# Recurrent block: value products as steps of their own, and the additions to the mixed inputs on VectorE

### Which function is being tuned?

```python
xa = _ln(x, ln1_w, ln1_b)
sx = jnp.concatenate([state[:, 1:2] - xa[:, :1], xa[:, :-1] - xa[:, 1:]], axis=1)
xxx = jnp.tanh((xa + sx * maa_x) @ maa_w1).reshape(b, l, 5, DM)
xxx = jnp.einsum('blfd,fde->blfe', xxx, maa_w2)
xm = xa[:, :, None] + sx[:, :, None] * (maa_stack + xxx)
xk, xw, xv, xr, xg = (xm[:, :, j] for j in range(5))
...
def step(s, rkvw):
    r_t, k_t, v_t, w_t = rkvw
    a = k_t[..., :, None] * v_t[..., None, :]
    out = jnp.einsum('bhi,bhij->bhj', r_t, u * a + s)
    s = a + w_t[..., :, None] * s
    return (s, out)
_, out = jax.lax.scan(step, s0, rkvw)
...
og = ((og - m) / jnp.sqrt(va + 1e-05)).reshape(b, l, e) * gn_w + gn_b
x1 = x + og * g @ Wo.T
```

### Which lines change?

It reorders the slot table; it takes the three VectorE operations that prepare the output of a sequence (the products of the values with `usum`, and their sum) out of the scan's TURNED step into steps `own0` and `own1`; and it moves the ten additions of `xa` to the mixed inputs per turn from GpSimd to VectorE, behind the evictions of the mixing products.

```diff
     SLOTS_OF = [
-        [("e", "fv0"), ("p", "x2")],
-        [("e", "fv1"), ("p", "stats"), ("l", "v0x")],
-        [("l", "u"), ("l", "v0y"), ("l", "ut"), ("p", "whiten")],
-        [("p", "n1"), ("l", "g0x"), ("f", "gn_mean"), ("p", "shift"), ("l", "v1")],
-        [("f", "gn_var"), ("f", "gn_div"), ("l", "g0y"), ("l", "g1x"), ("l", "g1y")],
-        [("p", "h"), ("f", "gate")],
-        [("p", "a0")],
-        [("f", "o0"), ("p", "a1")],
-        [("f", "o1"), ("p", "td"), ("p", "sum3")],
-        [("f", "stats"), ("p", "k0x"), ("p", "k0y")],
-        [("f", "whiten"), ("p", "w"), ("p", "k1x")],
-        [("p", "k1y"), ("p", "sum2"), ("f", "n2")],
-        [("p", "m4"), ("p", "r0")],
-        [("p", "r1"), ("p", "first")],
-        [("f", "shift"), ("f", "fk0"), ("f", "fr0"), ("p", "uk")],
-        [("f", "fk1"), ("f", "fr1")],
+        [("e", "fv0"), ("p", "x2"), ("l", "v0x")],
+        [("e", "fv1"), ("p", "stats")],
+        [("l", "u"), ("l", "v0y"), ("l", "ut")],
+        [("p", "whiten"), ("f", "gn_mean"), ("p", "n1"), ("l", "v1"), ("l", "g0x"), ("f", "gn_var"), ("p", "shift")],
+        [("f", "gn_div"), ("l", "g0y"), ("l", "g1x"), ("l", "g1y"), ("f", "gate")],
+        [("p", "h"), ("l", "own0"), ("p", "a0")],
+        [],
+        [("p", "a1")],
+        [("f", "o0"), ("f", "o1")],
+        [("p", "td"), ("p", "sum3"), ("p", "k0x"), ("f", "stats")],
+        [("p", "sum2"), ("p", "w"), ("p", "k0y"), ("p", "k1x")],
+        [("f", "whiten"), ("p", "k1y"), ("f", "n2")],
+        [("p", "m4"), ("p", "r0"), ("l", "own1")],
+        [("f", "shift"), ("p", "r1"), ("p", "first")],
+        [("p", "uk"), ("f", "fk0")],
+        [("f", "fk1"), ("f", "fr0"), ("f", "fr1")],
     ]
...
         @block.vector
...
+            def xm_sums(i, s):
+                for name, h in {"a0": SUMMED[0:2], "a1": SUMMED[2:4], "sum3": SUMMED[4:6], "sum2": SUMMED[6:8], "m4": SUMMED[8:10]}[s]:
+                    j = int(name[1])
+                    dve.wait_ge(*(m4_half(i, 1) if (name, h) == ("m4", 0) else R_.out(i, name, h)))
+                    part = xm[j][:, 2 * h:2 * h + 2, :].rearrange("p k (g t) -> p (k g) t", g=G)
+                    nc.vector.tensor_tensor(part, part, xT[0][:, 2 * h:2 * h + 2, :, 1:T + 1].rearrange("p k g t -> p (k g) t"), ALU.add)\
+                        .then_inc(*xm_ready.up())
...
                     ins.then_inc(*R_.emptied["dve"].up(G))
+                    xm_sums(i, s)
+                elif s in ("sum3", "sum2"):
+                    xm_sums(i, s)
                 elif s[0] == "a":
...
                         ins.then_inc(*R_.emptied["dve"].up())
+                    xm_sums(i, s)
...
+                elif s[:3] == "own":
+                    g = int(s[3])
...
+                    if (i + -1).exists():
+                        dve.wait_ge(*R_.full(i + -1, "gn", 1))
+                    dve.wait_ge(*R_.out(i, max("ut", "v", key=lambda name: R_.at[(name, 1)]), 1))
+                    own = o[:, g, :].rearrange("p (n e j) -> p n e j", e=2, j=HD)
+                    nc.vector.tensor_tensor(own, of_heads(v_pad), sums(0), ALU.mult).then_inc(*own_ready.up())
+                    dve.wait_ge(*v_moved[g](i, 16))
+                    nc.vector.tensor_tensor(of_heads(v_last), of_heads(v_last), sums(1), ALU.mult).then_inc(*last_ready.up())
+                    dve.wait_ge(*own_ready(i, g + 1))
+                    dve.wait_ge(*last_ready(i, 2 * g + 1))
+                    nc.vector.tensor_tensor(own, own, of_heads(v_last), ALU.add).then_inc(*last_ready.up())
...
                 elif k == TURNED:
-                    if g == 0:
-                        if (i + -1).exists():
-                            dve.wait_ge(*R_.full(i + -1, "gn", 1))
-                        dve.wait_ge(*R_.out(i, "ut", 1))
...
-                    own = o[:, g, :].rearrange("p (n e j) -> p n e j", e=2, j=HD)
-                    nc.vector.tensor_tensor(own, of_heads(v_pad), sums(0), ALU.mult).then_inc(*own_ready.up())
-                    dve.wait_ge(*v_moved[g](i, 16))
-                    nc.vector.tensor_tensor(of_heads(v_last), of_heads(v_last), sums(1), ALU.mult).then_inc(*last_ready.up())
-                    dve.wait_ge(*own_ready(i, g + 1))
-                    dve.wait_ge(*last_ready(i, 2 * g + 1))
-                    nc.vector.tensor_tensor(own, own, of_heads(v_last), ALU.add).then_inc(*last_ready.up())
                     dve.wait_ge(*last_ready(i, 2 * g + 2))
                     dve.wait_ge(*S_.full(i, "s", g, k))
                     nc.vector.tensor_tensor(o[:, g, :], o[:, g, :], pS[:, 1, :], ALU.add).then_inc(*S_.emptied["dve"].up())
...
         @block.gpsimd
...
-                elif s in ("a0", "a1", "sum3", "sum2", "m4"):
-                    for name, h in {"a0": SUMMED[0:2], "a1": SUMMED[2:4], "sum3": SUMMED[4:6], "sum2": SUMMED[6:8], "m4": SUMMED[8:10]}[s]:
-                        j = int(name[1])
-                        pool.wait_ge(*(m4_half(i, 1) if (name, h) == ("m4", 0) else R_.out(i, name, h)))
-                        part = xm[j][:, 2 * h:2 * h + 2, :].rearrange("p k (g t) -> p (k g) t", g=G)
-                        nc.gpsimd.tensor_tensor(part, part, xT[0][:, 2 * h:2 * h + 2, :, 1:T + 1].rearrange("p k g t -> p (k g) t"), ALU.add)\
-                            .then_inc(*xm_ready.up())
```

More of the change, by code:

```diff
@@ L779, in fills @@
         name = {"gate": "gn"}.get(step, step)
-        if step[-1] == "x" or step in ("sum3", "sum2", "x2", "stats", "whiten", "shift", "uk", "first") or step[:3] == "gn_":
+        if step[-1] == "x" or step in ("sum3", "sum2", "x2", "stats", "whiten", "shift", "uk", "first", "own0", "own1") or step[:3] == "gn_":
             return []
@@ L1225, in project @@
             def project(i, par, s):
-                if s in ("sum3", "sum2"):
+                if s in ("sum3", "sum2", "own0", "own1"):
                     return
@@ L1578, in mix @@
                 return ins
+            def xm_sums(i, s):
[5 more added lines that the diff above has]
+                        .then_inc(*xm_ready.up())
             def project(i, par, s):
-                if s[-1] == "x" or s in ("sum3", "sum2"):
+                if s[-1] == "x":
                     return
@@ L1626, in project, with of_heads, sums @@
                     nc.vector.scalar_tensor_tensor(out=gate, in0=gate, scalar=1.0, in1=bank, op0=ALU.add, op1=ALU.mult).then_inc(*R_.emptied["dve"].up())
+                elif s[:3] == "own":
+                    g = int(s[3])
+                    def of_heads(tile):
+                        return tile[:, g, :, :].rearrange("p n (z j) -> p n z j", j=HD)[:, :, 0:3:2, :]
+                    def sums(which):
+                        return usum[:, g, which, :].rearrange("p (n e) -> p n e", e=2).unsqueeze(3).to_broadcast([P, NH // 2, 2, HD])
+                    if (i + -1).exists():
[8 more added lines that the diff above has]
+                    nc.vector.tensor_tensor(own, own, of_heads(v_last), ALU.add).then_inc(*last_ready.up())
                 elif s == "uk":
```

### What does the profiler show before the change?

The page is one execution under the profiler, slowest core; times in us unless marked ns, Lnnn a source line. Parts: engine busy times, 40 slices in busy tenths (PEclk is TensorE's granted clock), DMA queues, the critical chain, the costliest instruction groups (busy, mean ns, idle before and its releaser), DMA issues. The chain is left out here.

```text
span 4250.3 us, 78494 instructions
## 1 busy us (share of the span) xinstructions
PE 3984.5 (94%) x30176; PEld 2504.9 (59%) x30176; DVE 2213.1 (52%) x2705; ACT 1505.8 (35%) x2622; POOL 1416.7 (33%) x1178
## 2 busy tenths in 40 slices
PE   6999999996989999999999999986999999999998
PEld 5666666664666666666666666654545545545443
DVE  3666666663356666666666665325434434434420
ACT  2555555554233334443433443211322312222220
POOL 2333333342254555555555454102211211211210
PEclk8999999998999999999999999998999999999999
DMA  3221222212320001000001101133010110110100
GB/s 102 80 78 63 80 71 78 67 59 97 118 75 30 30 31 40 30 30 30 30 33 40 35 32 62 69 111 122 5 41 3 39 41 1 41 41 1 41 10 10
DMA packets 123612, 211.97 MB, mean 50 GB/s; under 512 B 19296, under 2 KB 39776, under 8 KB 121760
## 3 DMA queue, kind: packets, MB, share of 16 engines
q1 hardware_dynamic: 120736, 200.80, 13.7%
q10 hardware_dynamic: 2560, 6.29, 0.4%
HBM read 125.24 MB, written 67.11 MB: 45 GB/s over the span
## 5 line engine op out<-in xcount | busy, mean ns | idle before, releaser
L2116 PE MATMUL c_pR<-c_proj_w,c_fcT 128*128 128x512 f32 x1024 | 460.0, 597 | 7.2 <-PEq L1963 3.3
L2056 PE MATMUL c_pR<-s_Wfr,c_fc_w 128*128 128x512 f32 x1024 | 456.6, 596 | 6.5 <-issue 2.4
L718 POOL TENSOR_TENSOR a_S<-a_S,a_negmax 128x2048 f32<-128x2048 f32 x64 | 231.1, 3610 | 488.2 <-DVE a_negmax L652 488.2
L1642 DVE COPY_PREDICATED b_A<-b_mask,b_pS 128x2048 f32<-128x2048 uint32 x96 | 304.5, 3172 | 155.3 <-PE b_pS L1316 154.8
L1812 POOL TENSOR_TENSOR b_R<-b_R,b_Wh 128x512 f32<-128x512 f32 x192 | 221.8, 1155 | 446.3 <-PE b_pS L1316 446.3
L2056 PEld LDWEIGHTS c_pR<-s_Wfr,c_fc_w 128*128 128x128 f32 x1024 | 191.1, 190 | 245.6 <-issue 240.9
L2116 PEld LDWEIGHTS c_pR<-c_proj_w,c_fcT 128*128 128x128 f32 x1024 | 189.2, 190 | 235.3 <-issue 224.1
L2126 ACT ACTIVATE c_fcT<-c_pR,s_vec 128x512 f32<-128x512 f32 x128 | 88.0, 688 | 608.5 <-PE c_pR L2056 579.7
L2253 POOL TENSOR_TENSOR c_S<-c_S,c_negmax 128x1024 f32<-128x1024 f32 x64 | 121.4, 1897 | 523.4 <-DVE c_negmax L2199 523.4
L2227 DVE TENSOR_TENSOR c_res<-c_res,c_pR 128x512 f32<-128x512 f32 x128 | 88.0, 688 | 398.1 <-PE c_pR L2116 373.2
L1316 PEld LDWEIGHTS b_pS<-b_R,b_kT 32*128 32x128 f32 x6144 | 203.6, 196 | 128.8 <-issue 105.9
(11 more groups left out here) (262 smaller groups left out, 7808.6 us busy)
## 6 DMA issues: line engine op xcount, KB each, us to landing
a_c<-ctx SPq DMA_DIRECT2D x16, 512.0 KB, 3.8
a_x<-x SPq DMA_DIRECT2D x16, 512.0 KB, 4.8
a_kexp<-a_kT SPq DMA_DIRECT2D x512, 16.0 KB, 1.8
mid_cT<-a_cT SPq DMA_DIRECT2D x16, 512.0 KB, 2.7
a_xl<-x SPq DMA_DIRECT2D x32, 256.0 KB, 2.7
a_cl<-ctx SPq DMA_DIRECT2D x32, 256.0 KB, 3.1
mid_x<-a_xl SPq DMA_DIRECT2D x32, 256.0 KB, 3.1
mid_wy<-a_wy SPq DMA_DIRECT2D x32, 256.0 KB, 2.1
```

What stands on the lines that cost most here:

```text
L718: nc.gpsimd.tensor_tensor(S[n % 2][:, :, :], S[n % 2][:, :, :], negmax[n % 2][:, :].unsqueeze(2).to_broadcast([P, RH, T]), ALU.add)\
L1642: nc.vector.copy_predicated(A[:, :, :].rearrange("p q (n two h) -> p q n two h", two=2, h=h)[:, :, :, 1, :], masks[h][:, :].bitcast(U32).r ...
L2056: mm = nc.tensor.matmul(bank, w[:, c, at * P:at * P + P], src[:, c, :], start=(c == 0), stop=(c == KC - 1))
L2116: mm = nc.tensor.matmul(bank, fcT[part % 2][:, m, g * T:g * T + T], proj_w[:, KC * part + m, :], start=(m == 0), stop=(m == KC - 1))
```

### How long did it take before?

| | before |
|---|---|
| median of 3 runs | 4258.7 us |
| the profiled execution: time, span | 4252.37 us, 4250.3 us |
| PE busy | 3984.5 us (94%) |
| DVE busy | 2213.1 us (52%) |
| ACT busy | 1505.8 us (35%) |
| POOL busy | 1416.7 us (33%) |
| L1770 POOL, the additions to the mixed inputs | 160 of 1350 ns, 212.4 us |
| L1642 DVE, the predicated copies of the scores | 96 of 3172 ns, 304.5 us |
| granted TensorE clock, mean | 0.976 |

### What did the forecast say?

The prediction took TensorE as the bound, 185.80 of 200 us busy. Gains of 3.9 + 2 + 1.7, about 7.6 us a turn, less costs left net 3.9 us in 14 turns, 55 us: 4204 us, range 4165 to 4246.

### Did it help?

The kernel now needs 1.3% less time.

The changed kernel takes 4203.01 us (median of 4 runs, 4199.36 to 4207.19), the kernel before 4258.03 us beside it. The ratio is 0.9869, 95% interval 0.9852 to 0.9886: faster by 1.3%. The profiled execution has a span of 4203.2 us against 4250.3, and the mean granted clock is 0.981 instead of 0.976.

The account below looks back on a forecast made before the run.

Parts of the forecast that it names:

- wait before a1: TensorE before the second mixing products, queued on VectorE behind o0's addition and three value products: 3.93 us a turn, to go.
- The loss of cover: On TensorE, less cover before "n1" and a0 directly behind "h": estimated to cost 1 us more a turn.
- the wait on the predicated copy: TensorE before the score products: v0x moved beside fv0 covers the slow copy, saving 2 of 2.7 us a turn.
- The clock's share: TensorE's clock falls after its wait before a1; most of that loss goes, taken as 1.7 us a turn.
- The new gaps in the empty slot: Behind the state product, the oT copy, 1.32 us split and GpSimd product have less beside them: 1.7 us of gaps.
- The ten additions on VectorE: Ten sums at 0.68 us, 7 us a turn on VectorE, crowded between a0 and the third copy: 1 us allowed.
- the crowding named as the way to slower: VectorE sums at 1.66 us, ahead of copies releasing the score bank: 3 us longer a turn, near 4300 us; slower 0.09.

### Why was the prediction right?

**The main cause** is that three value products (the multiplications of the values with `usum` and their sum) no longer stand in VectorE's queue between the evictions of the first mixing products, a0, and the additions that free what TensorE needs next. Three numbers show it. With the value products as steps of their own and nothing else, the kernel was at 0.9905 of before (0.9887 to 0.9922), about three quarters of the change's 0.9869. With the changed kernel's value products put back into the TURNED step of the scan, the ratio was 0.999. And with the second mixing products, a1, ahead of the output product o0 alone it was 1.0046, slower. TensorE's wait before a1 went from 3.93 us a turn to 0.78 by the value products alone and to nothing in the whole change. Behind this wait the clock had been low too. The granted clock is the number 0.50 in this row of the kernel before, where TensorE had stood up to 2070.12 us:

```profile
2072.00:2074.00 2.00, 2.00 (x14) 1.12 (x11) 2.00 (x6) 0.00 (x0) 1.75 (x2) 0.50 0.00 0
```

It is the place of the products that counts and not their price. With only the additions moved to VectorE, GpSimd rested and the three took 0.68 us each, but they stood in the same place, and TensorE still waited 3.21 us before a1. With everything changed but the additions they took 3.28 us on average, more than the 3.02 of before, and that kernel had the whole gain.

**The total** was forecast at 4204 us and measured at 4203.01. In a turn the forecast was 3.9 us and the traces show 3.5: TensorE idles 4.9 us instead of 7.1 and works 1.2 less. The total is closer than its terms deserve. The loss of cover cost 2.2 us instead of 1 and the clock gave 1.2 instead of 1.7, together 1.7 us against the forecast. For it, the wait on the predicated copy, of which 2 of 2.7 us were counted, went whole but for the 1 us that the additions were allowed and gave back, and waits of 0.6 us a turn went that no term had named (5.5 us in all on the mixing evictions and 2.5 on ScalarE's part of the score copies). That these misses nearly cancel is luck. Fourteen turns at 3.5 us make 49 of the 55 us.

**The wait before a1, 3.9 us, was sized rightly, but put down to two things at once:** the place of o0 ahead of a1 and the queue of value products. Only the second counts by itself. Alone, the reordering moves the wait: 3.72 us before the score product and 2.71 before a1. It pays once the products are gone. The kernel with the changed table and value products and the additions left on GpSimd took 4191.11 us where the one with only the value products moved took 4209.99, on the same chip. In the latter TensorE waited 2.46 us for the 4.75 us predicated copy of the second sequence; in the changed table both output products, 7.13 us in one run, cover it.

**The clock's share** was taken as 1.7 us a turn, out of 0.03 of a turn. TensorE's busy time per turn fell from 0.928 x 99.0 = 91.9 us to 0.949 x 95.5 = 90.7 us for the same work (shares from the windows of 1400 to 2400 us), so 1.2. The granted clock there went from 0.97 to 0.99. With the value products alone moved it was 1.00, and the busy time 89.9 us: the forecast 1.7 was there to be had, and the next step gave part of it back.

**The step that failed** is "Moving v0x beside fv0 gives the slow predicated copy more cover: I count 2 of the 2.7 us a turn saved". That wait did shrink, from 38.2 to 13.7 us in total, 1.7 a turn. But with v0x, a 1.88 us piece of the value projection, moved back the kernel was as fast or faster, 0.9856 (0.984 to 0.9873). The cover was only lent. The score product behind the one that v0x had stood ahead of now waits 1.84 us for GpSimd, which stands at the variance of the layer norm, in order ahead of the product of k. In every second turn the clock fell behind that wait: eight transposes took 1.97 us there, 1.09 us where the clock was full, and such a turn takes 96.3 us where the others take 94.9. With v0x back every turn takes about 94.9. The prediction had allowed 1 us for less cover before n1 and a0; it measured 1.84 + 0.37 = 2.2 us, most of it not before n1 but before the score product ahead of it.

**The new gaps in the empty slot** were estimated at 1.7 us and measured 0.72 us (copy of oT) and 0.84 us (product of R), 1.6 together.

**The ten additions on VectorE** were allowed 1 us of TensorE's time. Each took 0.765 us on average, 7.6 us a turn where about 7 were forecast, and the 0.96 us wait on the predicated copy, 13.7 us in all, is theirs: with the additions left on GpSimd that wait is absent, and a turn takes 94.5 us on average instead of 95.5. The times do not tell the two kernels apart (0.9864 against 0.9869). So this part of the change brought nothing that was measured. By itself, without the rest, it cost 1.2% (1.0117, 1.0099 to 1.0136), by 1.28 us of additions ahead of the copy that frees the score bank and the lower clock behind that wait, 0.95 instead of 0.97. That is the crowding named as the way to slower. By itself it came to the 4300 us named for it, 4299.92 us, but with additions of 0.69 us each where 1.66 had been assumed: 2.6 of its 3.4 us a turn came from the clock. In the change it was absent only because the value products had left the same queue and the output products gave the copy 7.13 us of cover.

### What carries over to other kernels?

Before moving a step ahead of another in the order of TensorE, list what the evicting engine does, in its order, between the inputs of the one and the release that the other needs. Work there whose inputs have long been ready is what to move first; a reordering that leaves it in the queue only changes which product stands. And before moving a filler from one gap to another, ask which in-order engine had used the time it filled: its wait may be hidden there.

### What did the runs show of the hardware that had not been expected?

The fp32 value product with both inputs in SBUF takes 0.68 us alone and 1.66 us while GpSimd adds (the product at 2065.42 us before, beside this pair, which itself takes 2.32 us elsewhere):

```profile
2064.90 3.21 POOL L1770 TENSOR_TENSOR b_xm<-b_xm,b_xT 128x512 f32<-128x512 f32 x2
```

The mixing evictions, with one input in PSUM, took 3.23 us for eight in both kernels, and the first-level predicated copy of PSUM 4.7 to 4.8 us, whether GpSimd worked beside it or not. The Trainium skill, "SBUF — State Buffer", section "SBUF: two separate sides", says that VectorE and GpSimd hold a shared port pair in turns, and that a VectorE operation with two SBUF inputs is one that needs it; the trace agrees. It makes the moment of such an operation part of its price. The second of the three value products fell from 1169 ns on average to 682 in the changed kernel without being changed, while the first rose from 731 to 1195: in its new place GpSimd works beside it for one of the two sequences, and it took 1.76 us there (2032.38 us).

The same copy instruction has two prices by its pattern: 4.75 us at the first level of scores, where it copies runs of 2 elements, and 2.38 us at the next two, with runs of 4 and 8.

The clock did not follow the length of the wait ahead of it. Granted clock, column after POOL, in the value-products-alone kernel, where TensorE stood 2.46 us up to 2049.9, and in the changed one, where it stood 1.84 us up to 2013.16:

```profile
2049.90:2052.00 2.10, 2.08 (x37) 1.86 (x38) 1.04 (x2) 0.00 (x0) 0.72 (x1) 1.00 0.00 0
```

```profile
2015.00:2017.00 2.00, 2.00 (x9) 1.79 (x8) 2.00 (x1) 1.96 (x4) 2.00 (x2) 0.50 0.89 348
```

The first stays at 2.4 GHz, the second is at 1.2 GHz. In the changed kernel itself the same wait of 1.84 us costs its clock in one turn and not in the next; the same 32 score products show it one turn apart:

```profile
2204.40 1.69 PE L1316 MATMUL b_pS<-b_R,b_kT 32*128 32x128 f32 x32 [1.84 <-POOL b_kT L1824]
...
2300.73 1.17 PE L1316 MATMUL b_pS<-b_R,b_kT 32*128 32x128 f32 x32 [1.84 <-POOL b_kT L1824]
```

The turn with the fall takes 96.3 us and the one without 94.9, so the fall costs 1.4 us in every second turn, 0.7 on average. What decides it was not settled here.
